# A transformer block on one core: the choosing phase's three projections as products of high and low halves

## The chip, the cores and the metric

One core of one Trainium2 chip runs the whole program as a single launch. The metric is device time in microseconds (us); lower is better. The engines named below are PE (TensorE, matrix products and transposes), PEld (its weight loads), DVE (VectorE), ACT (ScalarE), POOL (GpSimd) and SP (DMA issue). They run side by side, each in the order of its own instruction list, and meet only at semaphores. Matrix results land in PSUM, eight banks of 128 partitions by 512 words of fp32; everything else lies in SBUF.

## The reference, cut to what matters

Four layers are applied one after another to x, of 128 batches with 64 tokens of 128 features: an attention layer, the choosing layer below, a decoder block with two attentions, and a mixture of experts. The change is in the choosing layer alone:

```python
logits = sigmoid(einsum('bth,eh->bte', X, Wr))            # 8 experts
topk_vals, topk_I = top_k(logits.transpose(0, 2, 1), k)   # k = 8 of the 64 tokens
Xg  = take_along_axis(X, topk_I)                          # B, E, 8, 128
QKV = einsum('beki,eij->bekj', Xg, Wqkv)                  # Wqkv: 8 x 128 x 384
Q, K = rope(Q, topk_I), rope(K, topk_I)
A   = softmax(where(topk_I[q] >= topk_I[k], Q K^T / sqrt(128), -inf))
AV  = (A @ V) * topk_vals
out = scatter_add(AV @ Wo)                                # back to the chosen tokens
```

Each expert picks 8 tokens of each batch, projects them to query, key and value, rotates query and key by the token's position, lets the 8 attend to one another, and adds the result back at the tokens they came from.

## The kernel before, in words

The program is a row of phases with a barrier between them: attention (layer 0), `choice_phase`, attention (layers 1 and 2), and the mixture of experts. `x_res` stays in SBUF throughout. The weights `wqkv` (128 x 8 x 384, fp32) and `woe` are brought in during the first attention phase.

`choice_phase` works on groups of 16 batches; there are 8 groups. In a group the 128 partitions hold 16 batches times 8 chosen tokens, so each expert is one 128 x 128 by 128 x 384 product. Every engine has its own list, built by `in_steps` out of three pieces:

- `front(g)`: normalise the rows of group g (DVE `norm_moments`, POOL a power, DVE `norm_apply` into `xn`), transpose them (PE `make_xT`, ACT copies), the eight logits per token (`make_logits`) and their exponential (ACT).
- `prep(g)`: choose. DVE `choose` parts 0 to 3 turn exponentials into gate values and slots; PE `make_token_rows` transposes slots and gates; DVE `make_pick` builds the 0/1 matrix `pick`; PE `make_gathered` multiplies `xn` by `pick` (rounds 5 and 6, one PSUM bank each), which ACT copies to `xg`; PE `make_trig` gathers cosines and sines (rounds 7 and 8); PE `make_pickT` transposes the weighted picks (rounds 9 and 10). The rounds take turns in two PSUM banks, and round n waits until round n - 2 is copied out.
- `step(g)`: the attention of group g: `make_qkv` (two halves h of four experts), ACT copies each expert's 384 columns, DVE `rotate`, PE transposes (`make_qkT`), scores, DVE `shift` (maximum), ACT `exps` with sums, DVE `normalise`, PE `make_probT`, `make_av`, and the results' way back (`make_xpT`, `make_xp`, `make_out`, DVE `add_out`), which for group g - 1 runs inside step g.

The pieces overlap by an order written out by hand: inside step g stand `prep` of group g + 1 and `front` of group g + 2. On PE the order of a step is qkv(g), qkT(0), xpT(g-1), qkT(1), scores, xp(g-1), token rows(g+1), out(g-1), gathered(g+1), trig(g+1), probT(g), pickT(g+1), av(g), front(g+2). On DVE it is choose part 0, rotate(0), choose part 1, rotate(1), part 2, shift(0), part 3, shift(1), make_pick, norm_moments(g+2), add_out(g-1), normalise(0), normalise(1), norm_apply(g+2). Step 0 has no add_out, step 6 no front, step 7 neither prep nor front.

The lines that the argument below touches, as numbered in the profile: L2025 the power on POOL, L2094 gathered, L2106 trig, L2133 qkv, L2052 all transposes, L2161 av, L2256 the copies to `xg`, L2278 the copies of qkv, L2346 and L2362 the norm, L2379 the last instruction of choose part 0, L2429 the first of rotate, L2447 the division in `normalise`, L2454 add_out, L2484 the phase's first memset. Elsewhere in the program, the mixture-of-experts phase already computes products from high and low halves in fp32r: ACT casts (`late_x_hi`), DVE subtracts from PSUM (`late_x_lo`, L1791), POOL subtracts in SBUF (`late_gate_lo`, L1194), and PE runs three products (L1441 to L1443).

Of the kernel before, what the change touches and what calls it, by code (L numbers as in the profile page):

```python
# [1897 lines left out]
def choice_phase(nc, ps, C, x_res, wqkv, woe, w_loaded):  # L1898
# [9 lines left out]
    with ExitStack() as ctx:  # L1908
        def sb(name, shape, dt=F32):
            return ctx.enter_context(nc.sbuf_tensor("ch_" + name, shape, dt))  # L1910
# [25 lines left out]
        pickw = sb("pickw", [P, GT, 2, E * KC])  # L1936
        xg = sb("xg", [P, 2, E, NB, KC])
        trig = sb("trig", [P, 2, E, P])
# [12 lines left out]
        inv = sb("inv", [P, 2, 4])  # L1951
        prob = sb("prob", [P, 2, 4, P])
        probT = sb("probT", [P, 2, 4, P])
# [7 lines left out]
        def bank(n):  # L1961
            return ps[:, 2 + n % 6, :]
# [12 lines left out]
        pick_ready = sem("pick_ready")  # L1975
        pickw_ready = sem("pickw_ready")
        qkv_ready = sem("qkv_ready")
        qkv_copied = sem("qkv_copied")
# [20 lines left out]
        out_ready = sem("out_ready")  # L1999
        out_added = sem("out_added")  # L2000

        def tiles(g, k=0, n=GT):
# [19 lines left out]
        def _(pool):  # L2022
# [17 lines left out]
            def step(g, s, first, more, more_rows):  # L2040
                if more:
                    prep(g + 1, 1 - s)
                if more_rows:
                    front(g + 2)

            in_steps(pool, front, prep, step)

        @block.tensor
        def _(pe):
# [49 lines left out]
            def make_trig(g, s):  # L2099
                for n in (7, 8):  # L2100
                    round_(g, n)
                    for t in range(4):


                        e = 4 * (n - 7) + t
                        last = nc.tensor.matmul(prep_bank(n)[:, t * P:(t + 1) * P],  # L2106
                                                pick[:, e].rearrange("p t b k -> p (t b k)"),
                                                C["trig"], start=True, stop=True)
                    last.then_inc(prep_ready, 1)
# [14 lines left out]
            def make_qkv(g, s, h, first=False):  # L2124
                if h == 0 and not first:


                    pe.wait_ge(av_copied, g * 2)
                for e in range(4):
                    if h == 1:  # L2130

                        pe.wait_ge(qkv_copied, nth(g, 8, e))
                    nc.tensor.matmul(bank(6 * h + e)[:, 0:3 * D], xg[:, s, 4 * h + e].rearrange("p b k -> p (b k)"),  # L2133
                                     wqkv[:, 4 * h + e, :], start=True, stop=True).then_inc(qkv_ready, 1)

# [86 lines left out]

            pe.wait_ge(w_loaded, 32)
            pe.wait_ge(mask_set, 1)
            in_steps(pe, front, prep, step)

        @block.scalar
        def _(act):
# [19 lines left out]

            def by_expert(dst, n):

                return dst.rearrange("p e b k -> p b e k")[:, 8 * n:8 * n + 8]

            def prep_gathered(g, s):
                for n in (5, 6):
                    act.wait_ge(prep_ready, nth(g, NP, n))
                    A.copy(by_expert(xg[:, s], n - 5), prep_bank(n).rearrange("p (b e k) -> p b e k", e=E, k=KC)  # L2256
                           ).then_inc(prep_copied, 1)
# [50 lines left out]
            def step(g, s, first, more, more_rows):  # L2308
# [25 lines left out]
                if not more:  # L2334
                    copy_results(g)

            in_steps(act, front, prep, step)

        @block.vector
        def _(dve):  # L2340
# [64 lines left out]
            def make_pick(g, s):  # L2405
# [7 lines left out]
                last.then_inc(pick_ready, 1)  # L2413

            def norm(g):
                norm_moments(g)
                norm_apply(g)

            def prep(g, s):
                for part in range(4):  # L2420
                    choose(g, s, part)
                make_pick(g, s)

            def rotate(g, s, h):
# [32 lines left out]
            def step(g, s, first, more, more_rows):  # L2457
# [17 lines left out]
                if not first:  # L2475
                    add_out(g - 1)
                normalise(g, 0)
                normalise(g, 1)
# [127 lines left out]
```

## Time and profile before

| what | value |
|---|---|
| three timed runs | 2060.29, 2060.83, 2056.28 us; median 2060.29 |
| the profiled execution's own time | 2055.97 us |
| its span on the core | 2054.1 us |
| mean granted TensorE clock | 0.943 of full speed |
| PE busy | 1768.7 us (86%) |
| DVE busy | 1461.3 us (71%) |
| ACT busy | 1017.2 us (50%) |
| POOL busy | 717.6 us (35%) |
| choosing phase, first to last instruction | 334.4 to 590.7 us of the span |
| a step in its steady part | 27.9 us |

Busy time is the union of an engine's instructions; a share near 100% would mean that the engine itself is the bound. Shares are averages over phases with different limits, so a change inside one phase is read from that phase's rows. Durations of matrix instructions include their way through the array, so the distance from one to the next in a run of them is shorter than the duration of one. An fp32 product or transpose may appear as two records of one matmul each (128 records for the 64 products of L2133).

### The profile page before, as it was taken

How to read it: one execution, taken by the hardware profiler on the slowest of the kernel's cores; microseconds unless marked ns; L12 is line 12 of the kernel's file. 1: busy time of each engine (PE TensorE's matmuls, PEld its weight loads, DVE VectorE, ACT ScalarE, POOL GpSimd, SP SyncE). 2: the span in 40 equal slices, each digit the busy share in tenths (PEclk: the TensorE clock that was granted, in tenths of full speed). 3: DMA queues.
4: the chain of work that ended last, by engine and by line, in shares of the span. 5: the costliest groups of instructions: out<-in, count | busy, mean ns of one | idle time of the engine just before them, and what ended most of it. 6: DMA issues, size and time to landing. Idle time of an engine off the chain costs nothing. (4 is left out here: it accounts for less than half of the span.)

```text
span 2054.1 us, 48502 instructions
## 1 busy us (share of the span) xinstructions
PE 1768.7 (86%) x17988; PEld 1351.9 (66%) x17988; DVE 1461.3 (71%) x3885; ACT 1017.2 (50%) x2106; POOL 717.6 (35%) x827
## 2 busy tenths in 40 slices
PE   7999995888879999999999998898592899989950
PEld 4666664677756666666666666676482788878840
DVE  5777776777646888888888888479662677767751
ACT  5666562566644555555545553465250455545420
POOL 1111110111101322322222322576367355427876
PEclk9999997999979999999999999899796999999975
DMA  3100000000000000000110100600111455545642
GB/s 140 32 20 31 31 10 1 1 1 0 1 21 2 0 0 0 0 0 12 32 30 21 31 20 1 227 1 1 44 47 57 131 160 170 153 119 173 192 119 70
DMA packets 65696, 107.98 MB, mean 53 GB/s; under 512 B 8880, under 2 KB 25648, under 8 KB 65328
## 3 DMA queue, kind: packets, MB, share of 16 engines
q1 hardware_dynamic: 57392, 88.69, 14.0%
q0 software_dynamic: 8192, 17.84, 2.8%
q8 instruction: 65, 1.06, 0.2%
q14 instruction: 47, 0.39, 0.1%
HBM read 71.70 MB, written 34.80 MB: 52 GB/s over the span
## 5 line engine op out<-in xcount | busy, mean ns | idle before, releaser
L499 DVE TENSOR_REDUCE mx<-ps 128x8 f32<-128x512 f32 x384 | 261.9, 682 | 158.5 <-PE ps L698 158.4
L402 ACT ACTIVATE ex<-ps 128x512 f32<-128x512 f32 x384 | 230.2, 599 | 259.9 <-PE ps L719 257.9
L719 PE MATMUL ps<-pack,sh 128*128 128x128 f32 x1536 | 250.4, 285 | 29.5 <-DVE sh L501 28.8
L501 DVE TENSOR_TENSOR sh<-ps,mx 128x512 f32<-128x512 f32 x384 | 265.4, 691 | 13.2
L735 PE MATMUL ps<-vblk,ex 128*64 128x32 f32 x6144 | 254.6, 226 | 0.0
L735 PEld LDWEIGHTS ps<-vblk,ex 128*64 128x64 f32 x6144 | 211.7, 138 | 65.0 <-issue 65.0
L719 PEld LDWEIGHTS ps<-pack,sh 128*128 128x128 f32 x1536 | 168.8, 142 | 121.0 <-issue 62.6
L1327 ACT ACTIVATE late_hT<-ps 128x512 f32<-128x512 f32 x184 | 110.2, 599 | 236.2 <-PE ps L1443 236.1
L698 PE MATMUL ps<-kblk,qd 32*64 32x256 f32 x3072 | 205.9, 384 | 1.5 <-issue 1.5
L369 ACT ACTIVATE kblk<-ps,bkm,pack 128x512 f32<-128x512 f32 x192 | 139.0, 782 | 21.7 <-PE ps L663 21.7
L1206 POOL DMA_INDIRECT sent<-rows_in,late_slot_i x128 | 125.0, 977 | 51.8 <-issue 33.6
L698 PEld LDWEIGHTS ps<-kblk,qd 32*64 32x64 f32 x3072 | 108.2, 134 | 52.8 <-issue 7.3
L1823 DVE SCALAR_TENSOR_TENSOR late_yb<-ps,late_w,late_yb 128x128 f32<-128x128 f32 x456 | 128.0, 343 | 15.6 <-ACT late_yb L1338 9.4
L1813 DVE TENSOR_TENSOR late_hT<-ps,late_hT 128x512 f32<-128x512 f32 x123 | 84.8, 690 | 74.3 <-PE ps L1443 59.7
L316 POOL TENSOR_TENSOR zg<-z,pack 128x256 f32<-128x256 f32 x64 | 40.9, 640 | 216.6 <-DVE z L544 216.6
L1490 PEld LDWEIGHTS ps<-late_down,late_hT 128*128 128x128 f32 x808 | 105.3, 191 | 14.4 <-issue 4.9
L1490 PE MATMUL ps<-late_down,late_hT 128*128 128x128 f32 x808 | 106.6, 275 | 5.1 <-DVE late_yb L1823 3.3
L1194 POOL TENSOR_TENSOR late_gate_lo<-late_raw,late_gate_hi 128x512 fp32r<-128x512 f32 x38 | 49.2, 1294 | 139.8 <-ACT late_up_hi L1317 139.6
L408 ACT ACTIVATE onT<-ps,pack 128x256 f32<-128x256 f32 x96 | 45.6, 475 | 104.6 <-PE ps L744 104.6
L288 POOL TENSOR_TENSOR rstd<-veps,mhalf 128x4 f32<-128x4 f32 x32 | 32.6, 1019 | 179.7 <-DVE veps L470 179.7
L383 ACT COPY vblk<-ps 64x256 f32<-64x256 f32 x192 | 70.4, 367 | 48.8 <-PE ps L668 47.1
L313 POOL TENSOR_TENSOR sd<-mv,half 128x2 f32<-128x2 f32 x64 | 45.3, 707 | 138.9 <-DVE mv L532 138.9
(296 smaller groups left out, 3866.4 us busy)
## 6 DMA issues: line engine op xcount, KB each, us to landing
late_rows<-sent SPq DMA_DIRECT2D x38, 288.0 KB, 2.8
late_raw<-in_gate SPq DMA_DIRECT2D x38, 256.0 KB, 2.8
late_raw<-in_up SPq DMA_DIRECT2D x38, 256.0 KB, 3.2
late_down<-in_down SPq DMA_DIRECT2D x38, 256.0 KB, 3.5
done<-late_yb SPq DMA_DIRECT2D x38, 256.0 KB, 3.9
ctxT<-in_ctx SPq DMA_DIRECT2D x32, 256.0 KB, 2.9
sent<-late_rows SPq DMA_DIRECT2D x1, 6624.0 KB, 19.1
sent<-late_rows SPq DMA_DIRECT2D x1, 4320.0 KB, 30.8
```

The costliest lines, as they stand in the source:

```text
L369: last = nc.scalar.activation(kblk[:, s, :, j, :], by_batch(bank), ACT.Identity, bias=L.bkm[:, j:j + 1], scale=headmask[:, j:j + 1])
L402: nc.scalar.activation(ex[:, u % 2], UB[u % 4].rearrange("p (c n) -> p c n", n=P), ACT.Exp).then_inc(e_ready, 1)
L499: nc.vector.tensor_reduce(mx[:, u % 2], sc, AX.X, ALU.max).then_inc(max_done, 1)
L501: nc.vector.tensor_tensor(sh[:, u % 4].rearrange("p (h k) -> p h k", k=S), sc, mx[:, u % 2].unsqueeze(2).broadcast_to((P, HH, S)), ALU.sub ...
L698: last = nc.tensor.matmul(outs[w][64 * b:64 * b + 64, t * HQ * S:(t + 1) * HQ * S], qd[rows, s, n * S:(n + 1) * S], kblk[rows, s, n].rearr ...
L719: last = nc.tensor.transpose(UB[u % 4][:, c * P:(c + 1) * P], sh[:, u % 4, c * P:(c + 1) * P], ident)
L735: last = nc.tensor.matmul(OB[m][64 * b:64 * b + 64, col:col + 32], ex[:, u % 2, c, b * S:(b + 1) * S], vblk[:, s, 2 * (2 * m + t) + b, pai ...
L1206: nc.gpsimd.indirect_dma_start(sent[c], bass.IndirectOffsetOnAxis(slot_i[:, j, t:t + 1], 0), xw[:, t, :], None).then_inc(sent_off[c], 16)
L1327: nc.scalar.activation(sg[:, k % 2], GB_[k % 2], ACT.Silu).then_inc(silu_done, 1)
L1490: last = nc.tensor.matmul(YB[k % 2][:, t * D:(t + 1) * D], act_[job % 3][:, t * P:(t + 1) * P], down[:, tile % 2, e], start=True, stop=True)
L1813: V.tensor_tensor(act_[k % 3], UB[k % 2], sg[:, k % 2], ALU.mult).then_inc(act_ready, 1)
L1823: last = V.scalar_tensor_tensor(acc[:, tile % 2, t], y[:, t], w4[:, tile % 3, t, e:e + 1], acc[:, tile % 2, t], ALU.mult, ALU.add)
```

## The change

The gathered rows and `wqkv` are each split into a high part (rounded to fp32r) and a low part (the difference, also stored as fp32r). The fp32 product per expert becomes three fp32r products accumulated in PSUM: low x high, high x low, high x high.

- `xg` becomes `xg_hi`, written by the same ACT copies, and `xg_lo`, which DVE computes as PSUM minus `xg_hi` in a new function `low_gathered`, two instructions of 128 x 512 for each group. In `prep` it stands behind `make_pick`; in `step` behind `add_out` and ahead of `normalise`.
- The PSUM banks of rounds 5 and 6 are free only when `low_gathered` has read them, so `make_trig` waits for `gathered_split` as well.
- Once, at the phase's start, ACT copies all of `wqkv` to `wqkv_hi` (128 x 3072) ahead of its list, POOL subtracts to get `wqkv_lo` ahead of its list, and PE waits for that ahead of its own.
- `prob` is no longer a buffer of its own: `normalise` divides the exponentials in place.

```diff
@@ -1934,7 +1934,11 @@
         gateT = sb("gateT", [P, GT, E])
         pick = sb("pick", [P, E, GT, 2, KC])
         pickw = sb("pickw", [P, GT, 2, E * KC])
-        xg = sb("xg", [P, 2, E, NB, KC])
+
+        xg_hi = sb("xg_hi", [P, 2, E, NB, KC], F32R)
+        xg_lo = sb("xg_lo", [P, 2, E, NB, KC], F32R)
+        wqkv_hi = sb("wqkv_hi", [P, E, 3 * D], F32R)
+        wqkv_lo = sb("wqkv_lo", [P, E, 3 * D], F32R)
         trig = sb("trig", [P, 2, E, P])
         pickT = sb("pickT", [P, 2, GT, P])
         qkv = sb("qkv", [P, E, 3, D])
@@ -1949,7 +1953,8 @@
         pe_ = sb("pe", [P, 2, 4, P])
         sums = sb("sums", [P, 2, 4])
         inv = sb("inv", [P, 2, 4])
-        prob = sb("prob", [P, 2, 4, P])
+
+        prob = pe_
         probT = sb("probT", [P, 2, 4, P])
         avT = sb("avT", [P, 2, 4, P])
         xpT = sb("xpT", [P, NB, E, KC])
@@ -1974,6 +1979,9 @@
         choosing = sem("choosing")
         pick_ready = sem("pick_ready")
         pickw_ready = sem("pickw_ready")
+        gathered_split = sem("gathered_split")
+        wqkv_high = sem("wqkv_high")
+        wqkv_split = sem("wqkv_split")
         qkv_ready = sem("qkv_ready")
         qkv_copied = sem("qkv_copied")
         rotated1 = sem("rotated1")
@@ -1999,6 +2007,9 @@
         out_ready = sem("out_ready")
         out_added = sem("out_added")
 
+        def by_expert(dst, n):
+            return dst.rearrange("p e b k -> p b e k")[:, 8 * n:8 * n + 8]
+
         def tiles(g, k=0, n=GT):
             return x_res[:, bass.ds(g * GT + k, n), :]
 
@@ -2043,6 +2054,8 @@
                 if more_rows:
                     front(g + 2)
 
+            pool.wait_ge(wqkv_high, 1)
+            nc.gpsimd.tensor_tensor(wqkv_lo[:, :, :], wqkv[:, :, :], wqkv_hi[:, :, :], ALU.subtract).then_inc(wqkv_split, 1)
             in_steps(pool, front, prep, step)
 
         @block.tensor
@@ -2099,6 +2112,8 @@
             def make_trig(g, s):
                 for n in (7, 8):
                     round_(g, n)
+
+                    pe.wait_ge(gathered_split, nth(g, 2, n - 7))
                     for t in range(4):
 
 
@@ -2130,8 +2145,11 @@
                     if h == 1:
 
                         pe.wait_ge(qkv_copied, nth(g, 8, e))
-                    nc.tensor.matmul(bank(6 * h + e)[:, 0:3 * D], xg[:, s, 4 * h + e].rearrange("p b k -> p (b k)"),
-                                     wqkv[:, 4 * h + e, :], start=True, stop=True).then_inc(qkv_ready, 1)
+                    hi, lo = (x[:, s, 4 * h + e].rearrange("p b k -> p (b k)") for x in (xg_hi, xg_lo))
+                    out = bank(6 * h + e)[:, 0:3 * D]
+                    nc.tensor.matmul(out, lo, wqkv_hi[:, 4 * h + e, :], start=True, stop=False)
+                    nc.tensor.matmul(out, hi, wqkv_lo[:, 4 * h + e, :], start=False, stop=False)
+                    nc.tensor.matmul(out, hi, wqkv_hi[:, 4 * h + e, :], start=False, stop=True).then_inc(qkv_ready, 1)
 
             def make_qkT(g, s, h):
                 pe.wait_ge(rotated, nth(g, 2, h))
@@ -2221,6 +2239,7 @@
                     make_out(g, s)
 
             pe.wait_ge(w_loaded, 32)
+            pe.wait_ge(wqkv_split, 1)
             pe.wait_ge(mask_set, 1)
             in_steps(pe, front, prep, step)
 
@@ -2246,14 +2265,10 @@
                                       prep_bank(n)[0:S, :].rearrange("p (t b e) -> p t b e", b=2, e=32)[:, :, bb, 0:E])
                     last.then_inc(prep_copied, 1)
 
-            def by_expert(dst, n):
-
-                return dst.rearrange("p e b k -> p b e k")[:, 8 * n:8 * n + 8]
-
             def prep_gathered(g, s):
                 for n in (5, 6):
                     act.wait_ge(prep_ready, nth(g, NP, n))
-                    A.copy(by_expert(xg[:, s], n - 5), prep_bank(n).rearrange("p (b e k) -> p b e k", e=E, k=KC)
+                    A.copy(by_expert(xg_hi[:, s], n - 5), prep_bank(n).rearrange("p (b e k) -> p b e k", e=E, k=KC)
                            ).then_inc(prep_copied, 1)
 
             def prep_trig(g, s):
@@ -2334,6 +2349,8 @@
                 if not more:
                     copy_results(g)
 
+            act.wait_ge(w_loaded, 32)
+            A.copy(wqkv_hi[:, :, :], wqkv[:, :, :]).then_inc(wqkv_high, 1)
             in_steps(act, front, prep, step)
 
         @block.vector
@@ -2412,6 +2429,12 @@
                     last = V.tensor_tensor(picked(b, r), wide(slotT, r), iota[r], ALU.is_equal)
                 last.then_inc(pick_ready, 1)
 
+            def low_gathered(g, s):
+                for n in (5, 6):
+                    dve.wait_ge(prep_copied, nth(g, NP, n))
+                    V.tensor_tensor(by_expert(xg_lo[:, s], n - 5), prep_bank(n).rearrange("p (b e k) -> p b e k", e=E, k=KC),
+                                    by_expert(xg_hi[:, s], n - 5), ALU.subtract).then_inc(gathered_split, 1)
+
             def norm(g):
                 norm_moments(g)
                 norm_apply(g)
@@ -2420,6 +2443,7 @@
                 for part in range(4):
                     choose(g, s, part)
                 make_pick(g, s)
+                low_gathered(g, s)
 
             def rotate(g, s, h):
                 dve.wait_ge(qkv_copied, nth(g, 8, 4 * h + 3))
@@ -2474,6 +2498,8 @@
                     norm_moments(g + 2)
                 if not first:
                     add_out(g - 1)
+                if more:
+                    low_gathered(g + 1, 1 - s)
                 normalise(g, 0)
                 normalise(g, 1)
                 if more_rows:
```

## Rows read from the trace of the kernel before

**Rows 1.** The page's first part: busy us (share) and instructions of each engine.
```profile
PE 1768.7 (86%) x17988; PEld 1351.9 (66%) x17988; DVE 1461.3 (71%) x3885; ACT 1017.2 (50%) x2106; POOL 717.6 (35%) x827
```

**Rows 2.** Windows, one steady step: length, busy us by engine, clock, DMA share, GB/s.
```profile
424.90:452.80 27.90, 24.71 (x182) 20.34 (x178) 21.09 (x60) 18.76 (x49) 3.77 (x3) 1.00 0.00 1
```

**Rows 3.** Timeline of a steady step: start us, length us, engine, line, count [idle before].
```profile
427.71 0.61 DVE L2379 MAX8 ch_m<-ch_gatev 128x8 f32<-128x64 f32 x4 [0.15 <-DVE ch_gatev L2374]
427.81 0.48 ACT L2278 COPY ch_qkv<-ps 128x384 f32<-128x384 f32 x1 [0.17 <-PE ps L2133]
428.36 0.69 DVE L2429 TENSOR_TENSOR ch_rot<-ch_qkv,ch_trig 128x512 f32<-128x512 f32 x1
...
441.82 2.05 PE L2094 MATMUL ps<-ch_pick,ch_xn 128*128 128x128 f32 x16 [0.29 <-DVE ch_pick L2412]
...
443.71 2.00 PE L2106 MATMUL ps<-pack,ch_pick 128*128 128x128 f32 x16
443.91 0.59 ACT L2256 COPY ch_xg<-ps 128x512 f32<-128x512 f32 x1 [0.31 <-PE ps L2094]
...
444.33 1.29 DVE L2454 TENSOR_TENSOR x_res<-ps,x_res 128x512 f32 x2
...
446.55 0.69 DVE L2447 TENSOR_TENSOR ch_prob<-ch_pe,ch_inv 128x512 f32<-128x512 f32 x1
...
447.30 0.66 PE L2052 MATMUL ps<-pack,ch_prob 128*128 128x128 f32 x4 [0.16 <-DVE ch_prob L2447]
...
448.67 1.95 PE L2161 MATMUL ps<-ch_probT,ch_qkv 128*128 128x128 f32 x16
...
452.84 5.43 PE L2133 MATMUL ps<-wqkv,ch_xg 128*128 128x384 f32 x16
```

**Rows 4.** Timeline of the mixture-of-experts phase: two fp32r products, six apart.
```profile
1513.30 0.39 PE L1442 MATMUL ps<-late_x_hi,late_s_gate_lo 128*128 128x512 f32 x1
...
1514.69 0.39 PE L1442 MATMUL ps<-late_x_hi,late_s_gate_lo 128*128 128x512 f32 x1
```

**Rows 5.** Groups by line: out<-in shapes xcount | busy us, mean ns | idle before.
```profile
L1194 POOL TENSOR_TENSOR late_gate_lo<-late_raw,late_gate_hi 128x512 fp32r<-128x512 f32 x38 | 49.2, 1294 | 139.8 <-ACT late_up_hi L1317 139.6
...
L1791 DVE TENSOR_TENSOR late_x_lo<-ps,late_x_hi 128x512 fp32r<-128x512 f32 x54 | 36.8, 681 | 51.4 <-ACT late_x_hi L1323 51.4
...
L1177 POOL TENSOR_TENSOR late_zg<-late_z,pack 128x512 f32<-128x512 f32 x16 | 18.2, 1134 | 15.4 <-DVE late_z L1572 15.4
...
L291 POOL TENSOR_TENSOR nmr<-negmean,rstd 128x4 f32<-128x4 f32 x32 | 6.4, 201 | 2.5
```

**Rows 6.** Timeline of the phase's start, up to step 0.
```profile
334.39 0.91 DVE L2484 MEMSET ch_pick<- 128x1024 f32 x1 [1.32 <-PEq L60]
...
339.34 1.65 POOL L2025 TENSOR_TENSOR ch_rstd<-ch_veps,mhalf 128x8 f32<-128x8 f32 x1 [28.57 <-DVE ch_veps L2354]
...
358.91 1.65 DVE L2346 BATCH_NORM_STATS2 ch_stats<-x_res 128x6 f32<-128x128 f32 x8
...
362.67 0.59 ACT L2256 COPY ch_xg<-ps 128x512 f32<-128x512 f32 x1 [1.03 <-PE ps L2094]
...
363.31 2.14 DVE L2362 TENSOR_SCALAR ch_xn<-x_res,ch_mv,ch_rstd 128x128 f32<-128x128 f32 x8 [1.76 <-POOL ch_rstd L2025]
...
366.52 1.07 PE L2052 MATMUL ps<-pack,ch_xn 128*128 128x128 f32 x8 [0.72 <-issue]
```

**Rows 7.** Windows in step 0: columns as in rows 2.
```profile
375.70:377.80 2.10, 0.00 (x0) 0.00 (x0) 2.00 (x6) 1.07 (x2) 0.00 (x0) 1.00 0.00 0
...
381.30:385.60 4.30, 1.04 (x9) 0.80 (x8) 3.31 (x7) 3.48 (x20) 0.00 (x0) 1.00 0.00 2
...
386.30:389.70 3.40, 3.40 (x18) 3.40 (x17) 2.98 (x19) 1.17 (x2) 2.58 (x3) 0.50 0.01 2
```

**Rows 8.** Timeline of steps 0 and 7: gathered copy, probT; rotate behind the qkv copies.
```profile
388.91 0.59 ACT L2256 COPY ch_xg<-ps 128x512 f32<-128x512 f32 x1 [1.12 <-PE ps L2094]
...
390.96 1.04 PE L2052 MATMUL ps<-pack,ch_prob 128*128 128x128 f32 x8
...
565.34 0.69 DVE L2429 TENSOR_TENSOR ch_rot<-ch_qkv,ch_trig 128x512 f32<-128x512 f32 x1 [7.98 <-ACT ch_qkv L2278]
```

## The prediction, made before the changed kernel was run

> **What bounds the kernel now.** I read the page's engine totals first, then windows cut by step, then the timeline of one steady step instruction by instruction. The totals [rows 1] only say that no engine is full, so they decide nothing here. In one steady step [rows 2] PE is busy 24.7 of 27.9 us and DVE 21.1: neither is full, and what sets the step's length is a chain that changes engine. The timeline shows it [rows 3]. Part 0 of choosing ends on DVE at 427.71 + 0.61 = 428.32. The fourth expert's qkv copy, the other thing that rotate needs, ends on ACT at 427.81 + 0.48 = 428.29. Rotate starts at 428.36. So DVE's choosing and the qkv products end together, and a faster product alone starts rotate no earlier. From there DVE's list carries the step: add_out from 444.33 to 445.62, the two divisions, the second from 446.55 to 447.24. PE has waited 0.16 us for that one and transposes it at 447.30, and then runs without a stop through pickT into av (448.67) and the transposes of the next front; logits follow, and the next qkv starts at 452.84. Whatever is put on DVE ahead of the divisions moves the end of the step.
>
> **The change, part by part.**
>
> *The products.* Sixteen fp32 records of qkv take 5.43 us for eight experts [rows 3], starts 0.645 us apart per expert: the copies behind them are 0.48 long with 0.17 of waiting each. The nearest row for the new form is an fp32r product of 512 columns in the last phase: six products in 1514.69 - 1513.30 = 1.39 us [rows 4], 0.232 each. For 384 columns I take three quarters, 0.174, so three products take 0.52 us per expert and eight of them save 8 x 0.125 = 1.0 us of PE. Bounds: 3 x 0.232 = 0.70 if the time did not shrink with the columns (0.4 us a step lost), and 0.52. In steps 0 to 6 the saving is worth nothing, because choosing part 0 on DVE ends at 428.32 anyway [rows 3]. If that cover were gone, the first four experts would give 4 x 0.125 = 0.5 us a step. In step 7 there is no choosing, rotate waits only for the copies [rows 8], and 0.5 us is gained.
>
> *The low halves in a step.* The nearest row of DVE subtracting from PSUM into fp32r is 681 ns [rows 5]. Two neighbours of that size overlap a little: add_out's pair takes 1.29 [rows 3], so the second costs 0.6. Two more therefore push the divisions back by 1.2 to 1.4 us; I take 1.2. Their inputs are there: the second gathered copy ends at 443.91 + 0.59 = 444.50 [rows 3], before add_out does. The division in place has the same operands, one buffer less, and costs nothing more.
>
> *The new wait on PE.* Trig ran at 443.71 [rows 3], under DVE's norm and add_out. Now its first half waits for the first low half, 445.55 + 0.69 = 446.24, and its second for the next one, 446.83. Behind it in PE's list stand probT, pickT, av and the next front. Trig's sixteen records take 2.00 us [rows 3], the last running on while the next work starts, so PE is free at about 448.1, after the first division (446.43 + 1.2 = 447.6), and the first probT waits for trig instead. The second probT then follows at 448.6, behind its own division at 447.24 + 1.2 = 448.45, where it stood at 447.30: 1.3 us, and through pickT av starts 1.4 us later. ACT's copies of trig end by 448.9 and hold back nobody. I take 1.4 us a step, 1.2 to 1.5, for steps 1 to 5: 7.0 us.
>
> *Steps 0 and 6.* In step 0 there is no add_out, and the second gathered copy ends only at 388.91 + 0.59 = 389.50 [rows 8]; the low half behind it ends at 390.2 and the two divisions, 0.8 each, at 391.8. PE transposed the eight results from 390.96 on [rows 8], the second four 0.44 later at 391.4; now they start at 391.9: 0.5 us. Step 6 has add_out but no norm; no row here settles it, and between step 0's 0.5 and a steady step's 1.4 I take 1.1, since its order on PE is that of a steady step.
>
> *The weights at the start.* DVE's first instruction stands at 334.39 [rows 6]; ACT can begin there too, since the weights landed long before. Its copies take 0.48 for 384 columns and 0.59 for 512 [rows 3], 0.11 per 128, so 3072 columns take 0.59 + 20 x 0.11 = 2.8 us, to 337.2. Then POOL subtracts 3072 columns: 1294 ns at 512 columns with fp32r out, 201 ns at 4 [rows 5], so 2.15 ns a column and 6.8 us; with the slope of the fp32 row (1134) 5.9, and six times 1294 is 7.8. It ends near 344.0. Behind it in POOL's list stands the power for group 0, which began at 339.34 [rows 6] and which DVE, and through it everything, waits for. That is 4.7 us, 3.6 to 5.7.
>
> *Group 0's low halves.* DVE's norm of group 1 stood at 358.91, right behind pick [rows 6]. Now `low_gathered` comes between and waits for the copy that ends at 362.67 + 0.59 = 363.26; its second instruction ends at 363.98, so the norm moves by 5.1 us. Its last instruction ended at 363.31 + 2.14 = 365.45 and PE took it up at 366.52 [rows 6], so 1.0 of it is covered by pickT: 4.1 us.
>
> *The clock.* The change opens idle time on PE: 2.4 us between gathered (which ends at 443.87) and trig in each steady step, and some 4 us before the transposes of group 1. Step 0 shows what such gaps do [rows 7]. After a gap of 2.1 us with dense work around it (375.70 to 377.80) the granted clock stayed at 1.00, that is 2.4 GHz. After a stretch of 4.3 us with 1.04 us of work it fell to 0.50, 1.2 GHz, for 3.4 us in which PE was busy throughout: half of that, 1.7 us, is what one fall costs when PE is on the chain. The 4 us gap resembles the second, and I take 2 us for it, about one fall (nothing to 3). The 2.4 us gap lies between the two; I take a fall in every second one of the five steps, 5 x 0.5 x 1.7 = 4.2 us, with bounds 0 and 8.5.
>
> The Trainium skill speaks against the change here: its page "TensorE: Matmul & The Clock Gate", section "HAM oscillation — how this bites in real kernels", tells of a loop that waits between bursts of matmuls and finds the clock at half after each wait. [...] The trace agrees with it for the longer stretch [rows 7] and shows no fall after the shorter one.
>
> *The sum.* 4.7 + 4.1 + 2.0 + 0.5 + 7.0 + 4.2 + 1.1 - 0.5 = 23.1 us. The profiled execution took 2055.97 us, so 2079.1; the median of the three runs, 2060.29, stands 4.3 above it, two of three runs near it. I predict 2080 us.
>
> **The rivals.**
>
> *The clock holds in the steady steps.* The gap of 2.1 us that cost nothing [rows 7] speaks for it. Then 23.1 - 4.2 = 18.9 us: 2075. With the start's 2 us gone as well, 2073.
>
> *The clock falls in every step.* A mechanism of this kernel: the step repeats, so each gap stands between the same bursts, 2.05 us of gathered after a short wait ahead and trig behind [rows 3], and the half-speed stretch hits trig, probT, pickT and av, all on the chain. Then 23.1 + 4.3 = 27.4 us: 2083, or 2085 with step 6 too. [...]
>
> *The products are on the chain after all, and the kernel is faster.* Place: the start of rotate. If the copies, and not choosing, held DVE at 428.36, all eight experts' saving, 1.0 us a step, would count: 8 us. It decides only where the low halves fit into DVE's idle time (27.9 - 21.1 = 6.8 us a step [rows 2]) and the start's work is covered: 2056 - 8 = 2048. Against it: the 0.03 us between the two ends [rows 3] leaves nothing to gain, and DVE's idle time lies ahead of choosing, not ahead of the divisions. With the start's 8.8 us uncovered it ends within 0.2% of before.
>
> *The products don't take the fast form.* If an fp32r product of 384 columns cost as much as an fp32 one, an expert would take 1.9 us, rotate(0) would move by 4 x 1.3 = 5.2 us in each of eight steps, and the time would be about 2120. The six products in 1.39 us [rows 4] speak against it.
>
> **How the numbers follow.** My forecast 0.50, no falls of the clock in the steps 0.22, falls in every step 0.20, the products on the chain 0.04 (half of it faster, half the same), the products slow 0.02, and 0.02 for costs partly hidden so that the time stays within 0.2% (4 us, about what a measurement of this kernel can tell from no change). Slower 0.94, same 0.04, faster 0.02. The range takes the two clock cases and the bounds of the start and of the step: low 3.6 + 4.1 + 0 + 0.5 + 6.0 + 0 + 0.5 - 0.5 = 14.2 us above 2056, 2070, high 5.7 + 4.1 + 3.0 + 0.5 + 7.5 + 8.5 + 1.4 - 0.5 = 30.2 us, 2086, and 4 more for the spread of the runs. I give 2069 to 2091.
>
> **What would show it.** In the profile of the changed kernel: a POOL instruction of 6 to 8 us at the phase's start with the power behind it; steady steps of about 29.3 us without a fall and 31 with one; qkv copies about 0.52 us apart in step 7, with rotate in the steady steps still behind choosing part 0; trig directly behind the first low half, with PE idle 2.4 us ahead of it; half-clock stretches after such gaps. I am wrong if the low halves stand in idle time of DVE, if rotate moves ahead with the copies, or if POOL's subtraction ends before DVE needs the power.

## The result and the profile after

The changed kernel takes 2085.38 us, the median of six runs (2083.98 to 2087.67), beside 2060.56 us (2056.28 to 2063.79) for six runs of the kernel before: a ratio of 1.0124, 95% interval 1.011 to 1.0139. It is slower by 24.8 us. The two profiled executions, 2055.97 and 2079.87 us, differ by 23.9, and the choosing phase, from DVE's first memset to its last add_out, grew by 24.7, from 255.6 to 280.3 us.

The page of the changed kernel, span and engine totals, beside [rows 1]: every engine is a little busier and none is full, so again the totals decide nothing.

```profile
span 2078.1 us, 48667 instructions
...
PE 1773.2 (85%) x18052; PEld 1373.1 (66%) x18052; DVE 1475.3 (71%) x3901; ACT 1018.2 (49%) x2107; POOL 721.7 (35%) x828
```

The groups by line of the new instructions (columns as in [rows 5]): POOL's subtraction took 6.65 us, a low half 683 ns, and the division in place 692 ns. Trig, L2121, has risen to 399 ns in the mean, which is the first hint of the clock; the last line is its group in the kernel before, with 283.

```profile
L2121 PE MATMUL ps<-pack,ch_pick 128*128 128x128 f32 x128 | 27.1, 399 | 13.5 <-DVE ch_xg_lo L2435 13.5
...
L2435 DVE TENSOR_TENSOR ch_xg_lo<-ps,ch_xg_hi 128x512 fp32r<-128x512 f32 x16 | 10.5, 683 | 4.8 <-ACT ch_xg_hi L2271 4.8
...
L2058 POOL TENSOR_TENSOR ch_wqkv_lo<-wqkv,ch_wqkv_hi 128x3072 fp32r<-128x3072 f32 x1 | 6.6, 6649 | 26.5 <-ACT ch_wqkv_hi L2353 26.5
```

```profile
L2106 PE MATMUL ps<-pack,ch_pick 128*128 128x128 f32 x128 | 16.4, 283 | 0.0
```

**The start.** The timeline of the changed kernel, against [rows 6]:

```profile
334.20 2.75 ACT L2353 CAST ch_wqkv_hi<-wqkv 128x3072 fp32r<-128x3072 f32 x1 [2.65 <-PEq L60]
...
337.04 6.65 POOL L2058 TENSOR_TENSOR ch_wqkv_lo<-wqkv,ch_wqkv_hi 128x3072 fp32r<-128x3072 f32 x1 [26.49 <-ACT ch_wqkv_hi L2353]
...
339.17 4.54 DVE L2371 TENSOR_SCALAR ch_veps<-ch_mv 128x8 f32<-128x8 f32 x1
343.79 1.65 POOL L2036 TENSOR_TENSOR ch_rstd<-ch_veps,mhalf 128x8 f32<-128x8 f32 x1
...
363.40 3.78 PE L2107 MATMUL ps<-ch_pick,ch_xn 128*128 128x128 f32 x16 [1.93 <-DVE ch_pick L2429]
...
367.83 0.69 DVE L2435 TENSOR_TENSOR ch_xg_lo<-ps,ch_xg_hi 128x512 fp32r<-128x512 f32 x1 [1.01 <-ACT ch_xg_hi L2271]
368.44 1.63 DVE L2363 BATCH_NORM_STATS2 ch_stats<-x_res 128x6 f32<-128x128 f32 x8
...
370.90 0.17 DVE L2371 TENSOR_SCALAR ch_veps<-ch_mv 128x8 f32<-128x8 f32 x1
...
375.12 1.07 PE L2065 MATMUL ps<-pack,ch_xn 128*128 128x128 f32 x8 [3.60 <-DVE ch_xn L2379]
```

The power for group 0 starts at 343.79 behind POOL's subtraction. The moments of group 1 stand behind both low halves, 5.04 us behind the start of gathered where they stood level with it, and PE waits 3.60 us for that norm. One line was not expected: L2371, 0.17 us long at 370.90, took 4.54 at 339.17 and ended when POOL's subtraction did (343.71 and 343.69).

**A steady step.** The timeline, against [rows 3]; the last three lines are from step 6, where choosing and rotate stand as in the others:

```profile
426.19 2.05 PE L2107 MATMUL ps<-ch_pick,ch_xn 128*128 128x128 f32 x16 [0.23 <-DVE ch_pick L2429]
...
428.81 1.29 DVE L2478 TENSOR_TENSOR x_res<-ps,x_res 128x512 f32 x2
...
430.01 1.28 DVE L2435 TENSOR_TENSOR ch_xg_lo<-ps,ch_xg_hi 128x512 fp32r<-128x512 f32 x2
...
430.75 3.66 PE L2121 MATMUL ps<-pack,ch_pick 128*128 128x128 f32 x16 [2.51 <-DVE ch_xg_lo L2435]
...
432.22 0.69 DVE L2471 TENSOR_TENSOR ch_pe<-ch_pe,ch_inv 128x512 f32<-128x512 f32 x1
...
434.20 1.11 PE L2065 MATMUL ps<-pack,ch_pe 128*128 128x128 f32 x8
...
436.02 1.95 PE L2179 MATMUL ps<-ch_probT,ch_qkv 128*128 128x128 f32 x16
...
565.77 0.60 DVE L2396 MAX8 ch_m<-ch_gatev 128x8 f32<-128x64 f32 x4 [0.16 <-DVE ch_gatev L2391]
566.29 0.67 DVE L2453 TENSOR_TENSOR ch_rot<-ch_qkv,ch_trig 128x512 f32<-128x512 f32 x1
...
568.49 1.09 PE L2065 MATMUL ps<-pack,ch_qkv 128*128 128x128 f32 x8 [1.08 <-DVE ch_qkv L2458]
```

The pair of low halves stands between add_out and the divisions; PE idles 2.51 us ahead of trig; trig then takes 3.66 us where it took 2.00; and av starts 9.8 us behind gathered instead of 6.85. Rotate still follows choosing at once. The time that the products save is seen on PE: it waits 1.08 us for rotate's result, where the same line of before shows 0.25:

```profile
567.56 1.09 PE L2052 MATMUL ps<-pack,ch_qkv 128*128 128x128 f32 x8 [0.25 <-DVE ch_qkv L2434]
```

The windows of the changed kernel, columns as in [rows 2]: one step, and in it the stretch behind the wait, with the granted clock at 0.50, 1.2 GHz, while PE is busy throughout.

```profile
430.90:434.30 3.40, 3.40 (x17) 3.40 (x18) 3.33 (x11) 0.58 (x1) 0.00 (x0) 0.50 0.00 0
...
409.40:440.10 30.70, 25.06 (x190) 23.14 (x186) 22.22 (x62) 18.60 (x49) 3.77 (x3) 0.94 0.00 1
```

Such a stretch starts at 430.9, 461.6, 492.4, 523.1 and 553.8: one in every steady step.

### The profile page after: what moved, and what is told of

The parts are those of the page before. It is cut to its first block and busy times, and to the rows that moved or that the text cites. A ratio compares the mean times of both kernels' runs of the same rounds, so it can differ in the third digit from the quotient of the medians.

```text
span 2078.1 us, 48667 instructions
## 1 busy us (share of the span) xinstructions
PE 1773.2 (85%) x18052; PEld 1373.1 (66%) x18052; DVE 1475.3 (71%) x3901; ACT 1018.2 (49%) x2107; POOL 721.7 (35%) x828
```

## The experiments

Two theories stood for the 2.7 us that a steady step has grown: that about half of it is the clock, falling behind PE's wait in each step, and the other half the low halves on DVE; and the rival, that DVE's and PE's order alone make it. The start and the products were tried by themselves. In the runs below "phase" is the choosing phase's length in the profiled execution, 255.6 us before and 280.3 after, and "step" is the distance of the first instructions of choose, 27.9 to 28.2 before and 30.6 to 30.8 after, in the five steps between the choosing of group 2 and that of group 7. Each run is compared with executions of the kernel before on the same chip.

**The weights' low part behind the power** (on POOL, with PE's wait moved to the first qkv).

```diff
 def front(g):
     ...
+    if type(g) is int and g == 0:
+        pool.wait_ge(wqkv_high, 1)
+        nc.gpsimd.tensor_tensor(wqkv_lo[:, :, :], wqkv[:, :, :], wqkv_hi[:, :, :], ALU.subtract).then_inc(wqkv_split, 1)
+        pool.wait_ge(wqkv_split, 1)
...
-            pool.wait_ge(wqkv_high, 1)
-            nc.gpsimd.tensor_tensor(wqkv_lo[:, :, :], wqkv[:, :, :], wqkv_hi[:, :, :], ALU.subtract).then_inc(wqkv_split, 1)
```

> One edit: POOL subtracts the weights' low part behind the power for group 0 instead of ahead of it (POOL then waits some 18 us for the first pick), and PE waits for it only ahead of the first qkv. My theory (the power for group 0 is queued behind 6.65 us of subtraction): the power starts near 339.3 again instead of 343.8, the phase is 4.4 us shorter, 2085.4 - 4.4 = 2081 us. Rival (the start is covered by other work, and the loss is elsewhere): first qkv still at 378 and 2085 us.

Measured: 2085.49 us against 2058.58, ratio 1.0121 (1.0099 to 1.0143): nothing gained. The timeline of this kernel:

```profile
339.40 1.65 POOL L2036 TENSOR_TENSOR ch_rstd<-ch_veps,mhalf 128x8 f32<-128x8 f32 x1 [28.57 <-DVE ch_veps L2374]
341.02 6.65 POOL L2039 TENSOR_TENSOR ch_wqkv_lo<-wqkv,ch_wqkv_hi 128x3072 fp32r<-128x3072 f32 x1
341.09 8.46 DVE L2382 TENSOR_SCALAR ch_xn<-x_res,ch_mv,ch_rstd 128x128 f32<-128x128 f32 x8 [1.76 <-POOL ch_rstd L2036]
```

The power is back at 339.40, but DVE's norm, started 0.07 us behind POOL's subtraction, takes 8.46 us instead of 2.14 and ends 1.9 us behind POOL's end. Choose starts 19.41 us into the phase (17.46 after, 13.10 before). What I had expected fell: POOL's subtraction delays DVE also when nobody waits for POOL.

**The weights' low part on DVE**, behind the norm of group 0, at the end of `norm_apply`; POOL's subtraction is gone, and PE waits at its first qkv.

```diff
+                if type(g) is int and g == 0: 
+                    dve.wait_ge(wqkv_high, 1)
+                    V.tensor_tensor(wqkv_lo[:, :, :], wqkv[:, :, :], wqkv_hi[:, :, :], ALU.subtract).then_inc(wqkv_split, 1)
```

> The changed kernel with one edit: the weights' low part is one DVE instruction behind the norm of group 0, where DVE waits 4.3 us for the first exponentials, instead of one on POOL; the low halves stay where the change put them. My theory (POOL's 6.65 us cost 4.4 at its own place and more at the place that e1 gave it, because DVE's norm stood still while POOL ran): norm of group 0 in 2.1 us from 341.0, first exponentials' sum 13.1 us behind the phase's first memset instead of 17.5, steps as in the changed kernel, 2085.4 - 4.4 = 2081 us. Rival (the subtraction costs the start as much on DVE): 17 us, 2085.

Measured: 2077.86 us against 2061.81, ratio 1.0086 (1.0058 to 1.0114). The timeline of this kernel:

```profile
342.75 1.65 POOL L2036 TENSOR_TENSOR ch_rstd<-ch_veps,mhalf 128x8 f32<-128x8 f32 x1 [28.57 <-DVE ch_veps L2370]
344.43 2.14 DVE L2378 TENSOR_SCALAR ch_xn<-x_res,ch_mv,ch_rstd 128x128 f32<-128x128 f32 x8 [1.76 <-POOL ch_rstd L2036]
346.48 3.36 DVE L2383 TENSOR_TENSOR ch_wqkv_lo<-wqkv,ch_wqkv_hi 128x3072 fp32r<-128x3072 f32 x1
...
350.90 0.29 DVE L2391 TENSOR_SCALAR ch_ex<-ch_ex 128x256 f32<-128x256 f32 x1 [1.06 <-ACT ch_ex L2257]
```

The same subtraction takes 3.36 us on DVE, in time in which DVE waits for the exponential, and choose starts 13.10 us into the phase, as before. The start's 4.4 us are POOL's subtraction. The phase as a whole, 278.5 us, is only 1.8 shorter than the changed kernel's: from rotate(0) to the choosing of group 2, where the lists are the same, it took 29.06 us instead of 27.19, with more time at the half clock. That stretch took 28.92 in the kernel with the weights behind the power as well, so the phase and the total of a single run don't price the start; the place of choose does.

**Trig out of the low halves' banks**: trig goes to the scores' banks and waits for nothing new; pickT waits for the low halves instead.

```diff
 def make_trig(g, s):
     for n in (7, 8):
-        round_(g, n)
-        pe.wait_ge(gathered_split, nth(g, 2, n - 7))
+        if type(g) is not int or g > 0:
+            pe.wait_ge(e_ready, nth(g - 1, 2, n - 7))
...
-        last = nc.tensor.matmul(prep_bank(n)[:, t * P:(t + 1) * P],
+        last = nc.tensor.matmul(bank(n - 7)[:, t * P:(t + 1) * P],
```

> One edit: the two rounds of cosines and sines go to the two PSUM banks that hold the scores (free once the exponentials are taken) instead of the banks that the low halves still have to be read from, so trig waits for no low half; pickT and av wait for their banks instead. The low halves stay on DVE ahead of the divisions. My theory (the loss per step is half DVE's queue, half PE's gap with the clock's fall behind it): trig directly behind gathered, no half-clock stretch in the steady steps, a steady step of 27.9 + 1.2 = 29.1 us instead of 30.7, six steps, 2085.4 - 9.5 = 2076 us. Rival (DVE's queue alone makes the step longer, trig would have waited for nothing that matters): step 30.5 us, 2085 us.

Measured: 2086.29 us against 2058.58, ratio 1.0124 (1.0098 to 1.0151); the step is 30.6. In a steady step of this kernel's timeline trig has no wait ahead of it, and the wait has moved:

```profile
426.58 1.95 PE L2120 MATMUL ps<-pack,ch_pick 128*128 128x128 f32 x16
...
430.66 0.66 PE L2065 MATMUL ps<-pack,ch_pe 128*128 128x128 f32 x4 [2.12 <-DVE ch_pe L2473]
```

PE now idles 2.12 us ahead of probT, for the division that DVE reaches late, and this kernel's window behind it shows the half clock again:

```profile
431.40:434.70 3.30, 3.23 (x16) 3.23 (x17) 2.07 (x9) 2.08 (x4) 0.00 (x0) 0.51 0.00 0
```

The 29.1 that I had expected was missed: the wait for the banks is not the cause. At either of the two places the idle time has the same price.

**The gap filled**: in the changed kernel, eight fp32 products of two constants, which nobody reads, ahead of trig.

```diff
 def make_trig(g, s):
+    if type(g) is not int or g > 0:
+        pe.wait_ge(e_ready, nth(g - 1, 2, 0))
+        for t in range(8):
+            nc.tensor.matmul(bank(0)[:, t % 4 * P:(t % 4 + 1) * P], C["ident"], C["trig"], start=True, stop=True)
```

> One edit: between gathered and the wait for the low halves PE runs eight fp32 products of constants into a PSUM bank that nobody reads before it is written again (work that the reference does not need), so that the wait stays but PE is busy in it. My theory (the wait itself costs 1.4 us a step and the clock's fall another 1.4): granted clock 2.4 GHz throughout the steady steps, trig at the same place behind the low half, a steady step of 29.3 us, 2085.4 - 8 = 2077 us. Rival (the clock is a bystander, the wait alone costs 2.8): clock up, step still 30.7, 2085 us. Second rival (the added work delays trig): step above 30.7.

Measured: 2079.1 us against 2058.58, ratio 1.01 (1.0078 to 1.0122); phase 274.6. The window of one of its steps:

```profile
414.30:443.40 29.10, 25.23 (x203) 23.22 (x203) 22.17 (x62) 18.63 (x49) 3.77 (x3) 1.00 0.00 1
```

With more work on PE and DVE's order unchanged, the clock stays at 1.00 and the five steps' mean falls from 30.72 to 29.09. PE's lines in that step:

```profile
430.49 2.05 PE L2107 MATMUL ps<-ch_pick,ch_xn 128*128 128x128 f32 x16 [0.23 <-DVE ch_pick L2434]
432.38 1.95 PE L2116 MATMUL ps<-pack 128*128 128x128 f32 x16
...
435.05 2.05 PE L2126 MATMUL ps<-pack,ch_pick 128*128 128x128 f32 x16 [0.72 <-DVE ch_xg_lo L2440]
```

Trig still waits for the low half and starts 4.56 us behind gathered, as in the changed kernel (430.75 - 426.19), but takes 2.05 us instead of 3.66. So the added products did not move trig's start, and only the clock differs: it is 1.6 us of a step, and the rival theory is out.

**Both**: trig out of the banks and eight such products ahead of the wait for the first division.

```diff
 def make_probT(g, s, h):
+    if h == 0:
+        pe.wait_ge(qkT_copied, nth(g, 2, 1))
+        for t in range(8):
+            nc.tensor.matmul(bank(4)[:, t % 4 * P:(t % 4 + 1) * P], C["ident"], C["trig"], start=True, stop=True)
     pe.wait_ge(prob_ready, nth(g, 2, h))
```

> The kernel of e2 (trig in the scores' banks, free of the low halves; they stay on DVE ahead of the divisions) with eight fp32 products of constants, which nobody reads, on PE ahead of the wait for the first division, where e2 showed PE idle for 2.1 us and the clock falling in every step. My theory (the low halves on DVE's list cost 1.2 us a step by themselves, and the clock's fall behind whatever gap they leave makes the rest): no fall in steps 1 to 5, a steady step of 27.9 + 1.15 = 29.1 us instead of 30.6, 2086.3 - 6.5 = 2080 us. Rival (30.7 us is where the step comes to rest for another reason): 30.6 us, 2086.

Measured: 2081.82 us against 2061.81, ratio 1.0101 (1.0068 to 1.0134); step 28.9 to 29.1, phase 274.4. The window of one of its steps:

```profile
413.00:442.00 29.00, 25.35 (x203) 23.15 (x202) 22.23 (x62) 18.70 (x50) 3.77 (x3) 1.00 0.00 1
```

So with the clock up, PE's wait for the banks costs nothing beyond the delay of the divisions: the five steps' mean is 29.03, so 29.03 - 28.01 = 1.0 us a step is DVE's list alone.

**One fp32 product again**, everything else as in the changed kernel (the low halves are computed and not used).

```diff
-        xg_hi = sb("xg_hi", [P, 2, E, NB, KC], F32R)
+        xg_hi = sb("xg_hi", [P, 2, E, NB, KC])
...
-                    nc.tensor.matmul(out, lo, wqkv_hi[:, 4 * h + e, :], start=True, stop=False)
-                    nc.tensor.matmul(out, hi, wqkv_lo[:, 4 * h + e, :], start=False, stop=False)
-                    nc.tensor.matmul(out, hi, wqkv_hi[:, 4 * h + e, :], start=False, stop=True).then_inc(qkv_ready, 1)
+                    nc.tensor.matmul(out, hi, wqkv[:, 4 * h + e, :], start=True, stop=True).then_inc(qkv_ready, 1)
```

> One edit: the projection is the single fp32 product of before again (high rows kept in fp32, so that the low halves are computed and waited for but come out as zeros and are not used); splits, waits and queues stay. My theory (the products' saving is hidden behind choosing on DVE): qkv takes 5.4 us instead of 4.2 and the steady step is the same within 0.2 us; only step 7 gets 0.5 us longer, 2086 us. Rival (the products are on the chain and their saving hides a larger loss): 1.0 to 1.2 us more in each of eight steps, 2094 us.

Measured: 2086.3 us against 2058.58, ratio 1.0136 (1.0115 to 1.0157); step 30.8 to 30.9. The sixteen records take 5.43 us again instead of some 4.4, and the step is 0.1 longer:

```profile
414.01 5.43 PE L2150 MATMUL ps<-wqkv,ch_xg_hi 128*128 128x384 f32 x16
```

The products' saving is hidden. By itself this would be weak, since every kernel here with a fall in each step has steps of 30.5 to 30.9 us, whatever else was changed in it; but at the full clock the next experiment shows the same, a mean of 27.91 us with the short format beside 28.01 before.

**No low halves of the rows**: `low_gathered` and its wait are gone, and high x high stands in the place of low x high, so this part of the computation is left out.

```diff
-                    pe.wait_ge(gathered_split, nth(g, 2, n - 7))
...
-                    nc.tensor.matmul(out, lo, wqkv_hi[:, 4 * h + e, :], start=True, stop=False)
+                    nc.tensor.matmul(out, hi, wqkv_hi[:, 4 * h + e, :], start=True, stop=False)
...
-                low_gathered(g, s)
...
-                if more:
-                    low_gathered(g + 1, 1 - s)
```

> The low halves of the gathered rows are left out, with their waits (the product low x high takes the high half in its place, so that PE has the same three products); the weights' split at the start, the three products and the division in place stay. My theory (the low halves and what they set off, the gap on PE and the clock's fall, are the whole loss of a step): a steady step of 27.9 to 28.1 us at full clock, the start 4.4 us longer than before, step 7 0.5 us shorter, 2060 + 4 = 2064 us. Rival (the denser or longer list of products, or the clock by itself, makes the step longer): steps of 29 us or more, 2072 us or more.

Measured: 2062.19 us (ten runs) against 2057.31 (35 runs on that chip), ratio 1.0016 (1.0001 to 1.003); steps 27.8 to 28.0, phase 259.4. The window of one of its steps:

```profile
424.90:452.80 27.90, 23.61 (x187) 21.37 (x186) 21.01 (x61) 18.65 (x50) 3.64 (x4) 1.00 0.00 1
```

With POOL's 4.4 us at the start left in, steps 1 to 5 are those of before: the two low halves are the whole of their loss, clock and all.

**The same work in idle time**: low halves behind the norm of group g + 2 (second half first), trig and pickT in banks that are free then, the weights' low part on DVE. The cut shows the move in the step alone.

```diff
-                if more:
-                    low_gathered(g + 1, 1 - s)
                 normalise(g, 0)
                 normalise(g, 1)
                 if more_rows:
                     norm_apply(g + 2)
+                if more:
+                    low_gathered(g + 1, 1 - s)
```

> The same three products, with the low halves put into idle time: in a step DVE computes them behind the norm of group g + 2 (where it idles 4 us until the next exponentials) instead of ahead of the divisions; trig goes to the scores' banks and pickT to add_out's banks, so that the two banks can wait; at the start they stand between the moments and the norm of group 1, where DVE waits for POOL; the weights' low part is one DVE instruction behind the norm of group 0 instead of one on POOL. My theory: no step and no start is longer than before by more than 0.3 us, the full clock holds, step 7 gains 0.5: 2061 us, within 0.2% of before. Rival (the DVE work costs wherever it stands, since its idle time is taken up by something the timeline does not show): 1.2 us a step, 2068 us.

Measured: 2057.61 us against 2057.31, ratio 0.9995 (0.9981 to 1.001); phase 254.1. This kernel's timeline:

```profile
453.20 1.28 DVE L2445 TENSOR_TENSOR ch_xg_lo<-ps,ch_xg_hi 128x512 fp32r<-128x512 f32 x2
...
457.38 0.29 DVE L2399 TENSOR_SCALAR ch_ex<-ch_ex 128x256 f32<-128x256 f32 x1 [2.90 <-ACT ch_ex L2263]
```

All three products and both low halves are there, and DVE still waits 2.90 us for the exponential behind them: the steps are 27.9 and the clock holds. The whole loss was a matter of place, in DVE's list and in the banks.

**A version meant to be faster**: the last one, with the transposes of the next front between the two halves of av; and the same interleaving in the kernel before, with its fp32 product.

```diff
                 make_av(g, s, 0, more)
                 if more_rows:
-                    front(g + 2)
+                    pe.wait_ge(probT_copied, nth(g, 2, 1))
+                    make_xT(g + 2)
+                make_av(g, s, 1, more)
+                if more_rows:
+                    make_logits(g + 2)
```

> The kernel of e6 with one more change of order: PE makes the transposes of the next front between the two halves of av (into two other banks), and ACT copies them between the two copies of av, so that PE's 0.8 us of waiting for those copies is filled with the second av. My theory (the step's end runs through av, these transposes, the logits): 0.85 us less in each of steps 0 to 5, 2056 us, faster than before by 0.25%. Rival (the first rotate then waits for the qkv copies): no gain, 2061 us.

> The kernel before, without any low half, with the same change of order as e7 alone. My theory (the short format's saving is worth nothing in the steps): the same gain as e7 within 0.3%, 2055 to 2057 us. Rival (once the front comes earlier, the fp32 products are what rotate waits for and the short format pays): no more than half of e7's gain.

Measured: 2056.5 us with the short format, ratio 0.9994 (0.998 to 1.0007), and 2055.65 with fp32, ratio 0.9988 (0.9975 to 1.0002), both against 2057.31. Neither can be told from the kernel before, though the phases are 4.9 and 4.7 us shorter in the profile (250.7 and 250.9), so the faster kernel that I had expected is not shown. The steps are 27.1 to 27.25 with the short format and 27.4 to 27.8 with fp32, in the mean 27.18 and 27.51. In the fp32 kernel's timeline rotate now waits for the copy of the products, and no longer for choosing alone:

```profile
430.39 0.69 DVE L2439 TENSOR_TENSOR ch_rot<-ch_qkv,ch_trig 128x512 f32<-128x512 f32 x1 [0.18 <-ACT ch_qkv L2286]
```

There the faster products would be worth some 0.3 us a step, which the totals can't show.

## Why the prediction was right in its sum, and which step of it was not

The range held the time. The sum was made against the profiled execution and gave 2079.1 us, where that of the changed kernel took 2079.87; its median stands 5.5 above that, as the median of before stands 4.6 above its own. The 2080 us thus rest on the shortest execution on record: on the median known then, 2060.29, the sum gives 2083.4, and most of the distance from 2080 to the measured 2085.38 is that choice. By terms, 23.1 us beside 24.7 in the phase, measured in the profiles of before and after (the two parts of the steps are split by the filled gap; in the last row the end is that of the last add_out):

| term | predicted | measured | read from |
|---|---|---|---|
| weights at the start | 4.7 | 4.4 | choose starts 17.46 us into the phase, was 13.10 |
| group 0's low halves | 4.1 | 4.1 | gathered to the transposes of group 1: 11.72, was 7.59 |
| clock at the start | 2.0 | 1.8 | from there to rotate(0): 7.64, was 5.83 |
| step 0 | 0.5 | 2.1 | rotate(0) to the next choose: 27.19, was 25.09 |
| five steps, low halves | 7.0 | 5.4 | 29.09 with the clock up, was 28.01 |
| falls of the clock in them | 4.2 | 8.1 | 30.72, and 29.09 without them |
| step 6 | 1.1 | 0.8 | choose to av: 22.56, was 21.76 |
| step 7, products | -0.5 | -0.5 | av of step 6 to rotate: 5.59, was 6.09 |
| step 7, a fall that before had | 0 | -1.5 | av of step 7 to the end: 8.73, was 10.25 |

**The step that failed** is the clock: "I take a fall in every second one of the five steps". It fell in every one, so that term measured 8.1 us instead of 4.2, near its upper bound; this was the rival "The clock falls in every step", which had a chance of 0.20. The mechanism was the one described there, on a shorter piece of the chain: the half-clock stretch covers trig and ends as probT begins, and the gap filled removes it. The rival's 2083 for the profiled execution was not reached, because two sizes came out lower (1.1 us for 1.4 a step, and the start) and because one fall of the kernel before, in av of its step 7, did not come in the changed kernel. The line of before, and that of after:

```profile
580.40 3.39 PE L2161 MATMUL ps<-ch_probT,ch_qkv 128*128 128x128 f32 x16
```

```profile
606.74 2.05 PE L2179 MATMUL ps<-ch_probT,ch_qkv 128*128 128x128 f32 x16
```

Of the ten kernels tried besides, one shows that fall and nine do not, the kernel before with another order among them, so nothing ties it to the change. The sum was nearer than its terms by luck: 3.9 us too little for the falls in the steady steps and 1.6 too little in step 0 were met by 1.6 too much for the steps' low halves, 1.5 from step 7 and 0.8 from the smaller terms.

The page "TensorE: Matmul & The Clock Gate" of the Trainium skill, section "HAM oscillation — how this bites in real kernels", tells of a loop whose bursts of matmuls are shorter than the waits for data between them, and start at half clock each time. Here PE waits 2.5 us in a step of 30.7, which is another case, so the section could not settle the choice between every step and every second one. The trace does: five falls in five steps, 8.1 us.

**Right, and shown.** The products are hidden in steady steps (0.1 us when they were undone) and give 0.5 in step 7, where undoing them took it back (6.09 us from av of step 6 to rotate). An fp32r product of 384 columns follows the one before in 0.17 us (409.86, 410.03 and 410.20 in the first run of them at full clock; I took 0.174). POOL's subtraction took 6.65 us (6.8), the cast 2.75 (2.8), a low pair 1.28 (1.2 more on the divisions).

**Step 0** was priced by the divisions, to 0.5 us. They ended at 402.2, but probT started at 403.33, behind trig, which had waited 0.7 us longer than before and then ran at half clock, 3.75 us where it took 2.45. The step left out that a fall there was already in the kernel before [rows 7] and could get longer. How much of the 2.1 us is the change's is open: from rotate(0) to the choosing of group 2 the kernel without low halves took 26.84 us, and the two kernels that only move the weights' low part 28.92 and 29.06, beside 25.09 before and 27.19 after. The rows on the clock at the start and on step 0 hold for the two executions compared.

**The division in place** was left at nothing: 692 ns an instruction beside 737, and steps of before's length with it, once the low halves were moved. It was not tried alone.

## What to carry to other kernels

A faster product pays only where the copy behind it is what the next engine waits for; look first for what ends beside it, here DVE's choosing within 0.03 us. New instructions cost by their place in a list: the same low halves cost 2.7 us a step ahead of the divisions, clock included, and nothing behind the norm, where DVE waits for ACT anyway. Price a new wait on TensorE twice, once by what it delays and once by the clock behind it, and where the steps of a loop are alike, as here, reckon with the same fall in all of them.

## What the runs showed of the hardware

**A DVE tensor_scalar stands still while POOL subtracts.** One of 128 x 8 took 4.54 us instead of 0.17, and eight of 128 x 128 took 8.46 instead of 2.14, each where POOL ran a subtraction of 6.65 us over 128 x 3072. Of the eight the first alone was held, to POOL's end; the 4.54 us came again in every kernel that left the subtraction at its place. Not all of DVE's work was held: the norm's moments, which ran beside the same subtraction, took 1.65 and 0.64 us as before. In the changed kernel this hardly costs anything, since the power waits for POOL in any case; with the subtraction moved it ate the whole gain. The Trainium skill's page "SBUF — State Buffer", section "Who interferes with whom", states that the two engines share a pair of ports, that one instruction holds it to its end, and that tensor_scalar can be among those that need it. The trace agrees in that the hold lasts to the end of POOL's instruction; that ports are its reason, no run here shows. The prediction had not thought of it.

**The clock can be held up by work that nobody needs.** Eight products of constants in a gap of 2.5 us gave back 1.6 us a step. What stays open is why the gap of 2.1 us in step 0 [rows 7] left the clock at 1.00, while gaps of 2.12 and 2.51 us in the steady steps were followed by a fall each time; no run here separates the length of the gap from the work ahead of it.
